# Item 0's last layer norm ahead of item 1's statistics, and the first gate and up products split in halves around the router

### What is the reference?

```python
t = t + _L3_attn_ref(_ln_t(t), ...)
t = t + _L3_ffn_ref(_ln_t(t), ...)

def _L3_ffn_ref(x, router_w, bias, ...):          # x: (2, 256, 128), E = 16, TOP_K = 6
    router_logits = jnp.einsum('bsd,ed->bse', x, router_w) + bias
    hg = jnp.einsum('bsd,efd->bsef', x, shared_w_gate)
    hu = jnp.einsum('bsd,efd->bsef', x, shared_w_up)
    shared_out = jnp.einsum('bsef,edf->bsd', jax.nn.silu(hg) * hu, shared_w_down) / 2
    router_probs = jax.nn.softmax(router_logits, axis=-1)
    topk_p, topk_i = jax.lax.top_k(router_probs, K)
    ...   # each expert takes at most C token slots, counted in token order
    hg = jnp.einsum('ecd,efd->ecf', expert_in, w_gate)
    hu = jnp.einsum('ecd,efd->ecf', expert_in, w_up)
    expert_out = jnp.einsum('ecf,edf->ecd', jax.nn.silu(hg) * hu, w_down)
    ...
```

### What was edited?

On VectorE, item 0's norm is applied before item 1's statistics are taken; before, both statistics came first. On TensorE, four idle products ahead of item 0's transposes become three behind them. Then come the halves of the first two gate and up products that read item 0's tokens, then item 1's transposes, then the router for all four tiles, and then the other halves of those products. Gate and up products take a range of columns, and only the last half raises the semaphore.

```diff
-            tickets = []
-            for n in range(NB):
+            def attention_added(n):
                 dve.wait_ge(s["nl_psum"], n + 1)
                 for t in HALVES[n]:
                     last = nc.vector.scalar_tensor_tensor(t_a[:, t, :], ...)
                     last.then_inc(s["t6_ready"], 1)
                 dve.wait_ge(s["t6_ready"], (n + 1) * TPB)
-                tickets.append(norm_stats(t_a[:], 1e-5, HALVES[n]))
-
-            for n in range(NB):
-                norm_apply(tickets[n], t_a[:], HALVES[n])
+
+            attention_added(0)
+            ticket = norm_stats(t_a[:], 1e-5, HALVES[0])
+            attention_added(1)
+            norm_apply(ticket, t_a[:], HALVES[0])
+            ticket = norm_stats(t_a[:], 1e-5, HALVES[1])
+            norm_apply(ticket, t_a[:], HALVES[1])
...
-            stay_busy(4, 1)
             transposed(4, 0, bank(1))
-            transposed(4, 1, bank(3)[:, TOK:])
-            for t in range(TILES):
-                pe.wait_ge(s[f"xlT{t // TPB}_ready"], 3)
-                last = mm(bank(2)[:, t * E:(t + 1) * E], xlT[:, tokcols(t)], wt("peer", "router"), False, t == TILES - 1)
-            last.then_inc(s["router_psum"], 1)
-            pe.wait_ge(s["moe_in"], 16)
+            stay_busy(3, 6)
...
-                mm(bank((1, 6)[i % 2]), wt("moe", "wg")[:, j * P:(j + 1) * P], xlT[:]).then_inc(s["hg_psum"], 1)
+                ins = mm(bank((1, 6)[i % 2])[:, cols], wt("moe", "wg")[:, j * P:(j + 1) * P], xlT[:, cols])
+                if cols.stop == NT:
+                    ins.then_inc(s["hg_psum"], 1)
...
+            pe.wait_ge(s["moe_in"], 16)
+            pe.wait_ge(s["xlT0_ready"], 3)
+            gate_projection(0, batchcols(0))
+            up_projection(0, batchcols(0))
+            gate_projection(1, batchcols(0))
+            up_projection(1, batchcols(0))
+            transposed(4, 1, bank(3)[:, TOK:])
+            pe.wait_ge(s["xlT1_ready"], 3)
+            for t in range(TILES):
+                last = mm(bank(2)[:, t * E:(t + 1) * E], xlT[:, tokcols(t)], wt("peer", "router"), False, t == TILES - 1)
+            last.then_inc(s["router_psum"], 1)
...
             for i in range(2):
-                gate_projection(i)
-                up_projection(i)
+                gate_projection(i, batchcols(1))
+                up_projection(i, batchcols(1))
             pe.wait_ge(s["later_ready"], 1)
             pe.wait_ge(s["rmask_ready"], 1)
```

More of the change, by code:

```diff
@@ L1620, in _, with gate_projection @@
                 mm(bank(0)[:, tokcols(t)], t_a[:, t, :], ident, t == 0, False)
-            stay_busy(4, 1)
             transposed(4, 0, bank(1))
-            transposed(4, 1, bank(3)[:, TOK:])
-            for t in range(TILES):
-                pe.wait_ge(s[f"xlT{t // TPB}_ready"], 3)
-                last = mm(bank(2)[:, t * E:(t + 1) * E], xlT[:, tokcols(t)], wt("peer", "router"), False, t == TILES - 1)
-            last.then_inc(s["router_psum"], 1)
-            pe.wait_ge(s["moe_in"], 16)
-            def gate_projection(i):
+            stay_busy(3, 6)
+            def gate_projection(i, cols=slice(0, NT)):
                 j = (i - 1) % (PAIRS + 1)
@@ L1634, in gate_projection, with up_projection @@
                     pe.wait_ge(s["silu_ready"], i - 1)
-                mm(bank((1, 6)[i % 2]), wt("moe", "wg")[:, j * P:(j + 1) * P], xlT[:]).then_inc(s["hg_psum"], 1)
-            def up_projection(i):
+                ins = mm(bank((1, 6)[i % 2])[:, cols], wt("moe", "wg")[:, j * P:(j + 1) * P], xlT[:, cols])
+                if cols.stop == NT:
+                    ins.then_inc(s["hg_psum"], 1)
+            def up_projection(i, cols=slice(0, NT)):
                 j = (i - 1) % (PAIRS + 1)
@@ L1642, in up_projection @@
                     pe.wait_ge(s["gated_ready"], i - 4)
-                mm(bank(HU_BANKS[i % 4]), wt("moe", "wu")[:, j * P:(j + 1) * P], xlT[:]).then_inc(s["hu_psum"], 1)
+                ins = mm(bank(HU_BANKS[i % 4])[:, cols], wt("moe", "wu")[:, j * P:(j + 1) * P], xlT[:, cols])
+                if cols.stop == NT:
+                    ins.then_inc(s["hu_psum"], 1)
+            pe.wait_ge(s["moe_in"], 16)
[9 more added lines that the diff above has]
+            last.then_inc(s["router_psum"], 1)
             def down(j, stop=False):
```

### What did one profiled run look like?

How to read it: one execution, slowest core, us unless ns; L and a number is a source line. 1 busy time by engine, 2 the same in 40 slices (tenths; PEclk the granted TensorE clock), 3 DMA queues, 4 the chain that set the end, 5 groups by cost and what they waited for, 6 DMA issues and landing times.

```text
span 197.5 us, 2918 instructions
## 1 busy us (share of the span) xinstructions
PE 155.3 (79%) x885; PEld 95.6 (48%) x892; DVE 139.8 (71%) x708; ACT 82.5 (42%) x180; POOL 58.0 (29%) x100
## 2 busy tenths in 40 slices
PE   7889789898989959892895459702677799999893
PEld 2368569897758735551233123601244476444340
DVE  1663797991189774399997948999997468663571
ACT  4473558100648864727994026411100340633200
POOL 8692100475018500110532171525651102000000
PEclk9997999999999999998599558965599999999999
DMA  6930000000000000000000000000000000008911
GB/s 181 431 160 0 3 0 0 2 3 0 2 0 5 2 0 3 0 0 2 0 5 0 0 0 2 0 0 2 0 3 0 0 0 2 0 12 193 210 22 53
DMA packets 2403, 6.40 MB, mean 32 GB/s; under 512 B 193, under 2 KB 961, under 8 KB 2130
## 3 DMA queue, kind: packets, MB, share of 16 engines
q1 hardware_dynamic: 2240, 6.03, 10.1%
q10 hardware_dynamic: 146, 0.17, 0.6%
HBM read 5.91 MB, written 0.29 MB: 31 GB/s over the span
## 4 chain that ended last, share of the span: by engine, by line
PE 42%; DVE 32%; ACT 13%; POOL 5%; issue 4%; DMA 2%; POOLq 0%; DVEq 0%; ACTq 0%
PE ps L1241 37%; ACT arena L1115 6%; DVE simr L789 3%; DVE arena L644 3%; PE ps L1340 3%; DVE candr L806 2%; POOL gn_sh L345 2%; DVE conv_sb L793 2%; DMA x_sb<-x 2%; DVE conv_sb L784 2%; PE ps L1251 1%; DVE arena L811 1%; DVE arena L803 1%; DVE xl L484 1%; DVE arena L820 1%
## 5 line engine op out<-in xcount | busy, mean ns | idle before, releaser
L1241 PE MATMUL ps<-idle_work 128*128 128x512 bf16 (+2 forms) x89 | 28.3, 447 | 10.2 <-DVE arena L820 5.1
L1241 PE MATMUL ps<-arena,w_first 128*32 128x256 f32 (+1 forms) x200 | 20.0, 379 | 7.2 <-ACT arena L1115 4.8
L368 POOL TENSOR_TENSOR rstd<-veps,neg_half 128x2 f32<-128x2 f32 x10 | 7.4, 735 | 52.8 <-DVE veps L478 49.2
L1115 ACT ACTIVATE arena<-qrep,kcol 128x256 f32<-128x256 f32 x52 | 21.1, 494 | 0.2
L1241 PEld LDWEIGHTS ps<-idle_work 128*128 128x128 bf16 x96 | 9.8, 112 | 22.8 <-issue 7.9
L374 POOL TENSOR_TENSOR wprod<-wprod 128x256 f32<-128x256 f32 x20 | 14.2, 731 | 19.3 <-DVE wprod L662 19.3
L1241 PEld LDWEIGHTS ps<-arena,w_first 128*32 128x32 f32 (+1 forms) x200 | 13.3, 144 | 12.2 <-ACT arena L1115 5.9
L662 DVE TENSOR_TENSOR wprod<-ps,win_w 128x640 f32<-128x640 f32 x20 | 15.6, 817 | 1.6 <-PE ps L1340 1.3
L1241 PE MATMUL ps<-xlT,w_moe 128*128 128x512 f32 x36 | 16.1, 597 | 0.0
L1241 PE MATMUL ps<-w_first,wprod 128*128 128x128 f32 x100 | 12.7, 276 | 0.0
L398 POOL TENSOR_TENSOR arena<-conv_sb 128x64 f32<-128x64 f32 (+5 forms) x28 | 7.2, 297 | 18.0 <-DVE conv_sb L793 18.0
(11 more groups left out here) (246 smaller groups left out, 315.3 us busy)
## 6 DMA issues: line engine op xcount, KB each, us to landing
arena<-gate_dram SPq DMA_DIRECT2D x4, 512.0 KB, 7.9
w_moe<-pack_moe SPq DMA_DIRECT2D x1, 1728.0 KB, 10.3
w_peer<-pack_peer SPq DMA_DIRECT2D x1, 1057.5 KB, 6.6
w_conv<-pack_conv SPq DMA_DIRECT2D x1, 280.0 KB, 3.9
x_sb<-x SPq DMA_DIRECT2D x1, 256.0 KB, 3.6
out<-x1T SPq DMA_DIRECT2D x1, 256.0 KB, 2.1
w_mid<-pack_mid SPq DMA_DIRECT2D x1, 232.0 KB, 3.9
w_first<-pack_first ACTq DMA_DIRECT2D x1, 167.0 KB, 3.1
```

The lines of the kernel that those rows point to most:

```text
L368: nc.gpsimd.tensor_tensor(rstd[:, tiles], veps[:, tiles], neg_half[:, tiles], ALU.pow).then_inc(s["ln_rstd"], 1)
L1115: last = nc.scalar.activation(htan[:, b % 2, j, :], qrep[:, batchcols(n)], ACT.Tanh, bias=kcol[:, g:g + 1])
L1241: return nc.tensor.matmul(out, lhsT, rhs, start=start, stop=stop)
```

### How fast was the old version?

| what | value |
|---|---|
| median of 3 runs | 200.72 us (199.18 to 204.42) |
| the profiled execution, its own time | 199.24 us |
| its span in the trace | 197.5 us |
| busy over the span: TensorE products, VectorE, ScalarE, GpSimd | 79%, 71%, 42%, 29% |
| mean granted TensorE clock | 0.914 |
| chain that ended last: TensorE, VectorE, ScalarE, GpSimd | 42%, 32%, 13%, 5% |

### Faster or slower?

The edit cost 2.2% of the run time.

| | before | after |
|---|---|---|
| median of 5 runs each | 200.11 us (199.18 to 204.42) | 204.88 us (203.20 to 205.14) |
| ratio, 95% interval | | 1.0225 (1.0179 to 1.0271) |
| the profiled execution, its time and span | 199.24, 197.5 us | 203.20, 201.5 us |
| mean granted TensorE clock in it | 0.914 | 0.890 |

The changed kernel is slower.

A forecast was written before the change was run, and what follows sets the result against it. The prediction took TensorE as the limit before and after the change, with early products turning into a wait for the mask: 200.7 + 2.0 = 202.7 us, range 200.4 to 204.8 us.

The forecast's parts named there:

- TensorE waiting 1.8 us for the mask: Before the counting products: second halves fill TensorE only from 171.1 to 172.9 us, then it waits 1.8 us.
- the router and all behind it about 2.0 us later: Last attention onward: router ends near 171.1 instead of 169.10 us; mask, counting products, later products and store move some 2.0 us.
- Its sum up to the router's end: Item 0's norm ends near 166.05, TensorE is busy until about 169.1, the router ends at about 171.1 us.
- the router's four tiles: Router behind item 1's transposes and copy: all four tiles take at most 1.26 us.
- three idle products behind item 0's transposes: TensorE after item 0's transposes (about 0.42 us): three idle products, 0.78 us at 0.26 each, ahead of the halves.
- From those halves to the router: TensorE: four halves, half of 3.68 us, then item 1's transposes and copy, about 0.8 us, before the router.
- a fall to half speed: Products after the thinner stretch: some 5 us at half speed lose 2.5 us more; slower by over 2%, chance 0.15.
- a stretch with 1.20 of 3 us busy: Profile before the change: this stretch kept the full clock, so a fall after the thinner stretch was held unlikely.
- the 205.2 us that the prediction gave for a fallen clock: Whole kernel: about 205.2 us if the clock falls to half and costs 2.5 us more.

The follow-up runs named there:

- the wait filled: The changed kernel with six idle products on a free PSUM bank put into TensorE's wait for the mask; median 201.86 us, ratio 1.0081 (1.0039 to 1.0123).

### Why was the prediction right in its mechanism and low in the time?

**The main cause.** The change makes the router end 1.73 us later, counted from VectorE's first sum of the last attention (7.78 us after it instead of 6.05). From there VectorE and ScalarE need the same 3.59 us in both kernels until TensorE can use the mask of chosen experts. TensorE, which has done part of its first four gate and up products ahead of time, waits 1.77 us for it. That delay came in both profiled executions of the changed kernel. In the second of them it was all there was: the stage from the sum to the output's copy took 32.95 us instead of 31.21, and the part of it behind the counting products was as before (21.58 and 21.57 us). On 200 us, 1.73 us are 0.9%.

**Where the 1.73 us come from.** With VectorE's new order alone the router ended 0.83 us later, as item 1's statistics now stand behind item 0's norm; the whole stage grew by 0.83 us. With both orders, but the router ahead of all halves of products, it ended 1.26 us later. The other 0.43 us are the two router tiles of item 0, which now come after item 1's copy (from the copy's end to the router's end it is 1.11 us, and 0.68 with VectorE's order alone). Item 0's halves ahead of the router make the last 0.47 us. TensorE's new order without VectorE's delayed the router by 2.25 us, so VectorE's order costs time alone and saves 0.52 us together with TensorE's.

**The early products become a wait.** The prediction had TensorE waiting 1.8 us for the mask, and both profiles of the changed kernel show 1.77 us. It had the router and all behind it about 2.0 us later; 1.73 us were measured. Its sum up to the router's end was too long in two places. For the router's four tiles it took 1.26 us as an upper bound, a row of the kernel before that held a wait for item 1's copy; they took 1.07 us. And item 0's halves began 4.05 us behind the sum, where its terms give 4.20: it set three idle products behind item 0's transposes and left out ScalarE's copy, and the two ran side by side (166.93 to 167.74 and 167.13 to 167.51 us). From those halves to the router it had 2.64 us, and 2.66 were measured.

**The clock, held unlikely.** The prediction put a fall to half speed at 2.5 us and held it unlikely, since a stretch with 1.20 of 3 us busy had kept the full clock. In the first profiled execution of the changed kernel it fell: TensorE had 0.03 of 1.8 us busy, went back to work, and was then granted 0.50 for about 3.4 us, not 5. This cost 1.69 us between the counting products and the copy (23.26 us instead of 21.57). The Trainium skill, "TensorE: Matmul & The Clock Gate", section Terms, puts the penalty of a throttled stretch at its length times the share of clock lost. By that, 3.4 us at half clock would cost an estimated 1.7 us, and the trace agrees with its 1.69. In the second profiled execution of the same kernel the same wait left the clock at 1.00, and so it did in both profiles of TensorE's new order with VectorE's old one.

The step that was weak is the reason, one kept clock in one execution. The very stretch that it rested on, with a gap of 1.97 us in it, lies ahead of the change and is alike in all eight profiles. Seven kept the full clock there; the eighth, the first one with TensorE's new order and VectorE's old, did not (window, length, busy and count, granted clock, DMA share, GB/s):

```profile
72.00:75.00 3.00, 1.03 (x20) 0.90 0.00 0
75.00:78.00 3.00, 3.00 (x19) 0.50 0.02 5
78.00:81.00 3.00, 3.00 (x12) 0.50 0.00 0
...
84.00:87.00 3.00, 3.00 (x21) 0.90 0.00 0
```

In that profile the last attention's sum started at 168.09 us, and in the second profile of the same kernel at 164.02. The two were 0.16 us apart at the products ahead of the gap (71.90 and 71.74 us), and 4.08 us apart at the start of one row of VectorE behind it (93.81 and 89.73 us), so the 4.07 us arose there, in the stretch at half clock. Why the clock falls in one execution and not in another stays open.

**The time.** 202.7 us was forecast on 200.72, a ratio of 1.010. The first five runs gave 204.88 us, just over the range's upper end of 204.8, with 1.0225 (1.0179 to 1.0271); four later runs of the same kernel gave 202.49 us and 1.0124 (1.0040 to 1.0208), which holds the forecast. In the profile of the first five, the 4.0 us of growth are 1.73 us of delay, 1.69 us of clock, and 0.55 us ahead of the first changed instruction. No run shows that last part to be an effect of the change: the start of the sum lay between 162.94 and 164.02 us in seven of the eight profiles, alike up to it. The other four of the first five runs were 1.6 to 1.9 us slower still than the profiled one; they left no trace, and what slowed them stays open. That their times come near the 205.2 us that the prediction gave for a fallen clock is therefore in part luck.

### What carries over to other kernels?

Before filling an engine's early idle time with work from further down its queue, look at what stands behind that work: here a short product (the router, 1.07 us) starts a chain of 3.59 us on another engine, and putting products ahead of it delayed that start by 0.47 us. Work done early is worth nothing when the engine then waits for a chain that started later; compare the start of that chain, not how busy the engine is. Profile more than one execution before a loss behind an idle stretch is called the change's own, or a kept clock is called safe: the same wait was followed by a loss of 1.69 us in one execution and by none in the next.

### What did the hardware show that was not expected?

The same 1.77 us of TensorE idleness, in the same place of the program, was followed by half clock in one profile and by full clock in three. A gap of 1.97 us much earlier, alike in all eight profiles, brought half clock from about 74.4 to 84.6 us in one and left full clock in seven. The clock also fell without any wait for the mask, in the kernel with the router ahead of all halves: 1.28 of 2.7 us and then 0.91 of 1.1 us were busy, and from about 171.1 us the granted clock was 0.50. There, and behind the wait for the mask, the clock fell after TensorE had taken up work again; in the earlier gap it fell before (TensorE's next product started at 74.94 us).

A product cut in halves is hardly dearer than whole. Each product shows as two passes. A row of eight half passes takes 1.97 us and one of eight whole passes 3.68, but each row holds the end of its last pass. With the wait filled, the idle products behind eight half passes started 1.81 us after the first of them (171.09 to 172.90), so sixteen in one row would take some 3.8 us at full clock (1.81 + 1.97), an estimate.
